# Attention parts of two graphs packed on 128 rows, half-column projections, softmax read from PSUM

**Profiler page.** The page is one execution under the profiler, slowest core; times in us unless marked ns, Lnnn a source line. Parts: engine busy times, 40 slices in busy tenths (PEclk is TensorE's granted clock), DMA queues, the critical chain, the costliest instruction groups (busy, mean ns, idle before and its releaser), DMA issues.

```text
span 1460.4 us, 38529 instructions
## 1 busy us (share of the span) xinstructions
PE 1339.5 (92%) x13376; PEld 945.9 (65%) x13376; DVE 1315.3 (90%) x3198; ACT 762.4 (52%) x1692; POOL 867.6 (59%) x1013
## 2 busy tenths in 40 slices
PE   4699999999999999999999999999999999999984
PEld 3576666666666666666676666666666667666652
DVE  5779999999999999999999999999999999999965
ACT  4555546545545545545554654654554554554431
POOL 3546666556665555666555666555666655666553
PEclk9799999999999999999999999999999999999987
DMA  7221122221112221112222112222111222111200
GB/s 237 62 63 45 49 64 72 72 61 54 40 61 72 72 61 55 38 61 72 72 65 64 46 43 69 72 72 61 44 50 61 72 72 61 54 40 52 59 35 33
DMA packets 174992, 91.43 MB, mean 63 GB/s; under 512 B 138480, under 2 KB 166512, under 8 KB 174832
## 3 DMA queue, kind: packets, MB, share of 16 engines
q1 hardware_dynamic: 174960, 91.00, 21.4%
HBM read 40.64 MB, written 12.58 MB: 36 GB/s over the span
## 4 chain that ended last, share of the span: by engine, by line
DVE 30%; issue 21%; POOL 18%; PE 14%; ACT 14%; DVEq 1%; DMA 1%; SPq 1%; POOLq 1%; ACTq 0%
POOL d_half L735 6%; ACT px_hi L661 5%; POOL a_masked L751 5%; DVE s L939 4%; DVE stats L838 4%; PE bank L383 3%; PE bank L425 3%; POOL hT_F L761 3%; DVE d_full L917 3%; PE bank L445 3%; PE bank L396 3%; DVE s_max L945 2%; DVE den_F L880 2%; DVE c_F L917 2%; ACT k_hi L596 2%
## 5 line engine op out<-in xcount | busy, mean ns | idle before, releaser
L383 PE MATMUL bank<-w_hi,hT_E 128*128 128x384 f16 x1152 | 297.4, 327 | 18.7 <-DVE px_lo L1035 16.7
L383 PE MATMUL bank<-w_hi,hT_F 128*128 128x384 f16 x1152 | 292.5, 327 | 0.0
L735 POOL TENSOR_TENSOR d_half<-d_full,d_half 128x384 f16<-128x384 f32 x256 | 234.2, 926 | 87.7 <-ACT d_half L565 87.0
L565 ACT CAST d_half<-d_full 128x384 f16<-128x384 f32 x256 | 127.8, 512 | 233.4 <-DVE d_full L917 229.2
L373 PE MATMUL bank<-hT_A,w_hi 128*128 128x256 f16 x1152 | 194.9, 276 | 0.0
L383 PE MATMUL bank<-w_lo,hT_F 128*128 128x384 f16 x576 | 188.4, 327 | 0.0
L383 PE MATMUL bank<-w_lo,hT_E 128*128 128x384 f16 x576 | 188.2, 327 | 0.0
L383 PEld LDWEIGHTS bank<-w_hi,hT_E 128*128 128x128 f16 x1152 | 112.8, 98 | 106.3 <-DVE px_lo L1035 28.3
L742 POOL TENSOR_TENSOR s<-s,s_max 128x768 f32<-128x768 f32 x64 | 94.2, 1472 | 123.7 <-DVE s_max L945 123.7
L373 PE MATMUL bank<-hT_A,w_lo 128*128 128x256 f16 x576 | 159.3, 277 | 6.3 <-POOL hT_A L789 6.3
L425 PE MATMUL bank<-d_half,a_masked 128*128 128x384 f16 x768 | 140.7, 326 | 21.5 <-POOL d_half L735 18.2
(11 more groups left out here) (147 smaller groups left out, 3440.8 us busy)
## 6 DMA issues: line engine op xcount, KB each, us to landing
x_ln<-x SPq DMA_DIRECT2D x32, 384.0 KB, 3.1
x_res<-x SPq DMA_DIRECT2D x32, 384.0 KB, 3.1
qx_both<-q_both SPq DMA_DIRECT2D x128, 96.0 KB, 2.3
x_mid<-x_res SPq DMA_DIRECT2D x32, 384.0 KB, 2.7
x_old<-x_mid SPq DMA_DIRECT2D x32, 384.0 KB, 2.9
out<-c_F SPq DMA_DIRECT2D x32, 384.0 KB, 2.5
adj<-adj SPq DMA_DIRECT2D x64, 64.0 KB, 2.4
adj_E<-adj SPq DMA_DIRECT2D x32, 64.0 KB, 2.8
```

What stands on the lines that cost most here:

```text
L383: last = nc.tensor.matmul(out_ap, h_[:, c, hh, t * P:(t + 1) * P], wh[:, w, c, :], start=(n == 0), stop=(n == 3 * C - 1))
L565: nc.scalar.copy(d_half[:, t, side, 0, :], d_full[:, side, :])\
L735: nc.gpsimd.tensor_tensor(d_half[:, t, side, 1, :], d_full[:, side, :], d_half[:, t, side, 0, :], ALU.subtract)\
```

**Old kernel.**

| what | before |
|---|---|
| median of 3 runs | 1469.03 us (1467.03 to 1470.42) |
| the profiled execution's own time | 1462.13 us |
| its span | 1460.4 us |
| TensorE matmuls busy | 1339.5 us (92%), 13376 instructions |
| TensorE weight loads busy | 945.9 us (65%) |
| VectorE busy | 1315.3 us (90%), 3198 instructions |
| ScalarE busy | 762.4 us (52%) |
| GpSimd busy | 867.6 us (59%) |
| mean granted TensorE clock | 0.984 |

**Computes.**

```python
u = jnp.einsum('bid,bjd->bij', h, h) / temper          # temper = sqrt(384)
a = jax.nn.softmax(u, axis=-1)
delta = a * adjacency_matrix
attn = delta / (jnp.sum(delta, axis=-1, keepdims=True) + 1e-10)
hl = h @ wl.T + b_l
hs = h @ ws.T + b_s
hr = h @ wr.T + b_r
diag_a = jnp.diagonal(attn, axis1=1, axis2=2)
ctx = (jnp.einsum('bij,bjd->bid', attn * upper, hl) + diag_a[..., None] * hs
       + jnp.einsum('bij,bjd->bid', attn * lower, hr))
o = (ctx - mean) / jnp.sqrt(var + LN_EPS) * g + beta
return jax.nn.relu(o)
```

**Change tried.** The similarity of two graphs on one tile is no longer a 128x128 product of which two blocks are read, but two 64x64 blocks, each graph's in its own half of the PSUM partitions. The softmax reads PSUM directly, with the row maximum as the bias of the exponential and the row sum from the same instruction. The adjacency is multiplied beforehand with three masks (above, below, on the diagonal). The parts above and below lie beside each other in one row of 128, are split into fp16 halves and flipped in fp16. The projections wl and wr of one graph are stacked on the two halves of the partitions of one bank, as two matmuls of 64 columns of weights each; so a context product contracts over both parts at once, 64 rows of output per graph.

```diff
             def similarity(i, g, stage_):
                 wait_bank(pe, i, g, 0)
+                pe.nop(nofuse=True)
...
                         for left, right in ((0, 0), (0, 1), (1, 0)):
-                            last = nc.tensor.matmul(ps(g, 0)[:, tile], h_[:, c, left, tile], h_[:, c, right, tile],
-                                                    start=(n == 0), stop=(n == 3 * C - 1))
+                            for gr in range(G):
+                                at = slice(t * P + gr * N, t * P + (gr + 1) * N)
+                                last = nc.tensor.matmul(ps(g, 0)[gr * N:(gr + 1) * N, t * N:(t + 1) * N],
+                                                        h_[:, c, left, at], h_[:, c, right, at],
+                                                        start=(n == 0), stop=(n == 3 * C - 1))
...
+            def stack(out, r, h_, t, gr):
+                at = slice(t * P + gr * N, t * P + (gr + 1) * N)
+                n = 0
+                for c in range(C):
+                    for hh, wh in ((1, w_hi), (0, w_lo), (0, w_hi)):
+                        for side, which in enumerate((0, 2)):
+                            last = nc.tensor.matmul(out[side * N:(side + 1) * N, 0:D], h_[:, c, hh, at],
+                                                    wh[:, wround(r, which), c, :], start=(n == 0), stop=(n == 3 * C - 1))
+                        n += 1
+                return last
+
             def weigh(i, g, stage_, r, t):
-                for which in range(3):
-                    wait_bank(pe, i, g, 3 * t + which)
-                    dense(ps(g, 3 * t + which)[:, 0:D], wround(r, which), hT[stage_], t)\
-                        .then_inc(filled[g], 1)
+                for gr in range(G):
+                    wait_bank(pe, i, g, 3 * t + gr)
+                    pe.nop(nofuse=True)
+                    stack(ps(g, 3 * t + gr), r, hT[stage_], t, gr).then_inc(filled[g], 1)
+                wait_bank(pe, i, g, 3 * t + 2)
+                dense(ps(g, 3 * t + 2)[:, 0:D], wround(r, 1), hT[stage_], t).then_inc(filled[g], 1)
...
             def flip_attention(i, g, stage_, u):
-                pe.wait_ge(sem["attn" + stage_], due("attn" + stage_, u))
+                pe.wait_ge(sem["a_hi" + stage_], due("a_hi" + stage_, u))
+                pe.wait_ge(sem["a_lo" + stage_], due("a_lo" + stage_, u))
+                turned = ps(g, 0).bitcast(F16)
                 for t in range(T):
-                    last = nc.tensor.transpose(ps(g, 0)[:, t * P:(t + 1) * P],
-                                               attn[stage_][:, t, :, :].rearrange("p g j -> p (g j)"), ident[:, :])
+                    for half in range(2):
+                        at = (2 * t + half) * P
+                        last = nc.tensor.transpose(turned[:, at:at + P],
+                                                   a_pack[stage_][:, t, half, :, :].rearrange("p x j -> p (x j)"), ident_h[:, :])
...
             def context(i, g, stage_, u):
...
-                    for side in range(2):
-                        for ah, dh in ((1, 0), (0, 1), (0, 0)):
-                            last = nc.tensor.matmul(ps(g, t)[:, 0:D], a_masked[:, side, ah, t, :], d_half[:, t, side, dh, :],
-                                                    start=(n == 0), stop=(n == 5))
-                            n += 1
+                    pe.nop(nofuse=True)
+                    for n, (ah, dh) in enumerate(((1, 0), (0, 1), (0, 0))):
+                        for gr in range(G):
+                            own = slice(gr * N, (gr + 1) * N)
+                            last = nc.tensor.matmul(ps(g, t)[own, 0:D], aT[stage_][:, t, ah, own], d_half[:, t, gr, dh, :],
+                                                    start=(n == 0), stop=(n == 2))
...
+            def similarity_exp(g, stage_, u):
+                act.wait_ge(sem["u_nmax" + stage_], due("u_nmax" + stage_, u))
...
+                for t in range(T):
+                    nc.scalar.activation(u_s[stage_][:, t, :], ps(g, 0)[:, t * N:(t + 1) * N], ACT.Exp,
+                                         bias=u_nmax[stage_][:, t:t + 1], scale=float(D) ** -0.5,
+                                         accum_out=esum[stage_][:, t:t + 1]).then_inc(sem["exp" + stage_], 1)
+
+            def attention_hi(g, stage_, u):
...
+                for t in range(T):
+                    nc.scalar.activation(a_pack[stage_][:, t, 0, :, :], ea[stage_][:, t, 0:2, :], ACT.Identity,
+                                         scale=rden[stage_][:, t:t + 1]).then_inc(sem["a_hi" + stage_], 1)
+
+            def attention_turned(g, stage_, u):
...
+                nc.scalar.copy(aT[stage_][:, :, :, :], ps(g, 0).bitcast(F16)[:, 0:2 * T * P]
+                               .rearrange("p (t x i) -> p t x i", t=T, x=2)).then_inc(sem["aT_" + stage_], 1)
...
             def weigh_adjacency(stage_, u):
...
+                nc.gpsimd.tensor_tensor(ea[stage_][:, :, :, :], am[stage_][:, :, :, :],
+                                        u_s[stage_][:, :, :].unsqueeze(2).to_broadcast([P, T, 3, N]), ALU.mult)\
+                    .then_inc(sem["ea" + stage_], 1)
+
+            def side_adjacency(stage_, u):
...
+                for side in range(3):
+                    nc.gpsimd.tensor_tensor(am[stage_][:, :, side, :], adjs[stage_][:, :, :],
+                                            sides[:, side:side + 1, :].to_broadcast([P, T, N]), ALU.mult)\
+                        .then_inc(sem["am" + stage_], 1)
...
-            def mask(stage_, u):
...
-                for side, m in enumerate((later, earlier)):
-                    nc.gpsimd.tensor_tensor(a_masked[:, side, :, :, :].rearrange("p x t i -> p (x t) i"), src,
-                                            m[:, :].unsqueeze(1).to_broadcast([P, 2 * T, P]), ALU.mult)\
-                        .then_inc(sem["masked" + stage_], 1)
...
+            def similarity_max(g, stage_, u):
+                dve.wait_ge(filled[g], nth(g, u, 0))
+                nc.vector.tensor_reduce(u_max[stage_][:, :], ps(g, 0)[:, 0:T * N].rearrange("p (t j) -> p t j", t=T),
+                                        AX_X, ALU.max).then_inc(sem["u_max" + stage_], 1)
...
+            def attention_scale(stage_, u):
+                dve.wait_ge(sem["ea" + stage_], due("ea" + stage_, u))
+                nc.vector.tensor_reduce(side_sum[stage_][:, :, :], ea[stage_][:, :, :, :], AX_X, ALU.add)\
+                    .then_inc(sem["sides" + stage_], 1)
...
-                nc.vector.tensor_tensor(attn[stage_][:, :, :, :],
-                                        ea[stage_][:, :, :].unsqueeze(2).to_broadcast([P, T, G, N]),
-                                        rden[stage_][:, :].unsqueeze(2).unsqueeze(3).to_broadcast([P, T, G, N]), ALU.mult)\
-                    .then_inc(sem["attn" + stage_], 1)
-
-            def diagonal(stage_, u):
...
-                nc.vector.tensor_tensor(u_s[stage_][:, :, :], attn[stage_][:, :, 0, :],
-                                        eye[:, :].unsqueeze(1).to_broadcast([P, T, N]), ALU.mult)\
-                    .then_inc(sem["de" + stage_], 1)
...
+            def attention_lo(stage_, u):
+                for t in range(T):
+                    dve.wait_ge(sem["a_hi" + stage_], due("a_hi" + stage_, u, t + 1))
+                    nc.vector.scalar_tensor_tensor(a_pack[stage_][:, t, 1, :, :], ea[stage_][:, t, 0:2, :],
+                                                   rden[stage_][:, t:t + 1], a_pack[stage_][:, t, 0, :, :],
+                                                   ALU.mult, ALU.subtract).then_inc(sem["a_lo" + stage_], 1)
...
-            def flip_lo(g, stage_, u):
-                dve.wait_ge(sem["a_hi" + stage_], due("a_hi" + stage_, u))
-                nc.vector.tensor_tensor(a_half[:, 1, :, :], ps(g, 0)[:, 0:T * P].rearrange("p (t i) -> p t i", t=T),
-                                        a_half[:, 0, :, :], ALU.subtract).then_inc(sem["a_lo" + stage_], 1)
...
                 if live(u0):
                     score_sums(u0, 1)
+                if live(uF):
+                    attention_lo("F", uF)
```

More of the change, by code:

```diff
@@ L104 @@
     "z0": 2, "z1": 2, "zE": 2, "q_hi": 6, "tA_hi": 2, "tA_full": 2, "tE_hi": 2, "tF_hi": 3, "tF_full": 3, "v_hi": 2,
[L105 to L111, removed]
+    "expE": 2, "expF": 2, "d_hiE": 4, "d_hiF": 4,
+    "a_hiE": 2, "a_hiF": 2, "aT_E": 1, "aT_F": 1, "exp0": 2, "p_hi": 8,
+    "q_lo": 6, "tE_lo": 2, "v_lo": 2, "a_loE": 2, "a_loF": 2, "d_fullE": 4, "d_fullF": 4, "hsE": 2, "hsF": 2,
+    "u_maxE": 1, "u_maxF": 1, "u_nmaxE": 1, "u_nmaxF": 1,
+    "sidesE": 1, "sidesF": 1, "easumE": 1, "easumF": 1, "denE": 1, "denF": 1, "rdenE": 1, "rdenF": 1,
+    "diagE": 1, "diagF": 1,
     "s_t": 1, "madd": 1, "s_sum": 4, "s_max": 2, "p_lo": 8, "osum": 2, "o_ready": 2,
@@ L136, in build @@
         beta_col = sb("beta_col", [P, 1])
-        bias_rows = sb("bias_rows", [P, 6, D])
+        bias_rows = sb("bias_rows", [P, 2, 2, D])
         ident = sb("ident", [P, P])
```

(138 more changed lines are left out.)

63 lines of the change are left out of this document (18 added, 45 removed).

**Forecast.** TensorE was taken as the nearer bound (41.32 of each 43.40 us round), VectorE close at 40.65. Terms -1.9 + 1.2 + 0.5 - 1.0 = -1.2 us a round, 32 times about -40 us, gave 1425 us; range 1365 to 1530 us.

**Effect.** Run time went up by 1.7%.

| what | before | after |
|---|---|---|
| median of 4 runs | 1468.8 us (1467.03 to 1470.42) | 1495.25 us (1489.68 to 1523.47) |
| the profiled execution's own time, its span | 1462.13, 1460.4 us | 1523.47, 1521.7 us |
| TensorE busy, and not busy in the span | 1339.5, 120.9 us | 1334.1, 187.6 us |
| VectorE busy | 1315.3 us | 1319.1 us |
| GpSimd busy | 867.6 us | 845.6 us |

The change makes the kernel slower: ratio 1.0169, 95% interval 1.0141 to 1.0197. The traced execution of the change lies above its other runs (1489.68 to 1497.19 us, clock 0.955 to 0.960), which alone stand in the ratio; its trace is read for where the waits are, not for the total.

A forecast was written before the change was run, and what follows sets the result against it.

The forecast's parts named there:

- Halves of a pair run side by side; the context products save 1.9 us a round: TensorE's 24 matmuls of the two context products become 12 pairs of half-width matmuls; side by side, 12 x 0.16 = 1.9 us saved.
- The serial rival, 1835 us: Halves run one after the other: 72 more 0.16 us streams, +11.5 us a round; a quarter of the chance, wholly or partly.
- The stacked projections gain nothing: On TensorE, the 72 stacked projections of a round become 72 pairs of half-width matmuls, with no gain.
- Nothing for the similarity: On TensorE, each similarity (1.17 us for 18) halves its columns but has twice the instructions; nothing was counted.
- 16 changes of width at 0.05 to 0.1 us: Some 16 TensorE changes between whole and half width a round, estimated without a row: 0.8 to 1.6 us in all.
- 0.5 us more at the flip of F: TensorE's wait for VectorE at the flipped attention, 0.33 us before, grows by 0.5 us: low half behind second score sums.
- VectorE works 2 us less a round, and 1 us of TensorE's idle time comes back: VectorE loses 2.7 us a round, regains some work, about 2 us less; recovers perhaps 1 of TensorE's 2.1 us idle.
- The sum itself, -1.2 us in 32 rounds: Per round: -1.9 context products, +1.2 width changes, +0.5 flip wait, -1.0 idle time; 32 times about -40 us.

**Why the prediction was wrong.**

Forecast were 1425 us and 62% for faster; measured were 1495.25 us, slower by 1.7%. In the changed kernel TensorE transposes ("flips") the attention as two fp16 halves, a high one that ScalarE makes and a low one that VectorE makes. The main cause of the loss is where the low half of the second convolution round (F) stands in VectorE's order: behind the second score sums and their maximum (1.9 us) and beside GpSimd's subtraction, which stretches it from 0.7 to 1.8 us. TensorE's flip of F waits for it 3.5 us in each round (0.3 us before). In the traced execution the clock then falls to its lower level (0.54 granted over 3.40 us in one round, 1.6 us more; in 5 of 17 rounds it stays low for 6.8 us). With the low half made ahead of those score sums (and ScalarE's high half ahead of the first exponential of the scores), and all else of the change kept (the mended order below), the kernel took 1437.93 us, 0.9798 of the kernel before (0.9782 to 0.9814).

Point by point:

- *Halves of a pair run side by side; the context products save 1.9 us a round.* Right. Their busy time fell from 140.7 to 75.0 us (37.5 for E, the first convolution round, and 37.5 for F), 2.05 us a round. The serial rival, 1835 us, did not come about: pairs start 0.16 us apart. The Trainium skill, TensorEngine Tiling (Array Packing), section "Tiling Modes", has the tiles working in parallel, and this trace agrees.
- *The stacked projections gain nothing.* Right at the full clock: a pair every 0.16 us, as a whole-width matmul before.
- *Nothing for the similarity.* Too cautious: 1.18 us for one before, 0.76 us after, 0.8 us a round for both.
- *16 changes of width at 0.05 to 0.1 us.* The trace has 14 in a round, at about 0.10 us (0.26 instead of 0.16 us between two starts), some 1.4 us, inside the estimate.
- *0.5 us more at the flip of F.* This is the step that failed. The forecast saw that the low half stands behind the second score sums, and then wrote down a small number instead of adding up the queue ahead of it: 1.9 us of sums and maximum, then two instructions. It measured 3.2 us, and with 3.4 us at the lower clock behind it 4.8 us. That a stand of this length is followed by the lower clock was not considered at all; with TensorE kept at work in that wait by matmuls whose result is overwritten, the change took 1458.42 us, 36.8 us less.
- *VectorE works 2 us less a round, and 1 us of TensorE's idle time comes back.* Not in the change: VectorE was busy 1319.1 us against 1315.3 us, since the new low halves took 130.3 us (1.0 us each), many of them beside GpSimd. With the order mended they took 61.4 us, and VectorE 1234.8 us, 2.5 us a round less than before. But no idle time came back even then: TensorE was not busy for 146.1 us against 120.9 us before. Making GpSimd's second subtraction wait for the low half brought the kernel to 1472.79 us, level with the one before.

The sum itself, -1.2 us in 32 rounds, gives about 1431 us rather than 1425 us. That the mended order comes near it, with 1437.93 us, is in part luck: in its trace TensorE's work fell by 50.3 us, where the forecast's terms have 22 us (the similarity's 0.8 us a round is most of what they lack), and its idle time rose by 25.2 us, where they have it fall by 16 us. The two misses go opposite ways and largely cancel.

What stays open: the 57.3 us that the mended order gives back are the shorter wait, the clock and VectorE's shorter work together. The clock, with what follows from it, is about 37 us by the matmuls that filled the wait; the rest was not split, since an earlier low half shortens both the wait and VectorE's work. The mean clocks of the runs near 1495 us, 0.955 to 0.960 against 0.981 to 0.985 before, give 39 us, an estimate. Moving the flip behind F's projections instead took 1516.14 us, because two other waits, on VectorE and ScalarE (119.0 us), replaced the one (105.6 us).

**What to carry to other kernels.**

When a change moves an operand of one engine's next instruction to another point of a second engine's queue, add up all that stands ahead of it there, with the durations of the rows, and set that against the moment at which the first engine arrives; a wait that was 0.3 us is no bound for the new one. With two engines nearly full, a gain of one came out here only when the other delivered in time, so look for the earliest place in that one's queue at which the inputs are ready. And when a mended kernel lands near the forecast, compare the terms and not only the sum. Price a small VectorE operation on SBUF by what GpSimd does at that moment, and a stand of TensorE as long as those here (2.4 and 3.5 us) by the lower clock behind it as well.

**What the runs showed of the hardware.**

Two 64-column halves with 384 columns each run in the time of one whole-width matmul: 0.16 us between the starts of two pairs, with a change of weights at each matmul. A change between whole and half width cost about 0.10 us, in either direction. The clock fell to its lower level (1.2 GHz) in every round beside stands of 3.5 us in the change, for 3.4 or 6.8 us; in every round behind stands of 2.4 us when GpSimd's subtraction came after the low half, for 3.4 us; and in 7 of 17 rounds when the flip was moved and TensorE stood twice, 1.8 and 2.35 us. It held at 1.00 with the low half made early, where the longest stand of a round was 1.53 us, and with matmuls filling the wait. Half-width matmuls alone did not lower it: in the change the stacked projections of the first convolution, which do not follow the stand, took 329 ns each, as at the full clock. A VectorE operation of 128x128 with its inputs in SBUF took 0.34 us alone and 1.56 us beside a GpSimd operation of 1.5 us.
